# Jobs ordered by their longest way to the end, and score banks lent to projections and feed-forward tiles

## What was changed

Three things, in both schedules:

- The numbers set by hand (`urgency`, `ranks`, `first_rank`, `second_rank`) and the rule that kept values matmuls together are gone. The rank of a job is now its tail: the longest way by cost and lag from its start to the end, through what follows it and through its own stream.
- The three score banks are appended to the list of slots. Jobs marked `early` (projections, transposes into the stacks, the first 16 feed-forward tiles) may take them until the first scores job is scheduled. The first three scores wait for whoever had their bank last. Pieces are not `early`.
- The order of the rotary chunks goes from (0, 3, 1, 2) to (1, 3, 0, 2). The latent order stays.

```diff
-PLACES = (0, 3, 1, 2)
+PLACES = (1, 3, 0, 2)
...
+    def tails(self):
...
+        tail, ready = {}, [key for key in self.jobs if not open_for[key]]
+        while ready:
+            key = ready.pop()
+            engine, ns = self.jobs[key][:2]
+            way = 0.0
+            for later in after[key]:
+                other = self.jobs[later][0]
+                way = max(way, tail[later] + (0 if other == engine else self.LAG.get((engine, other), 150) + self.lands[key]))
+            tail[key] = ns + way
...
+        if key in self.opens and self.filled[self.slots + self.opens[key]] is not None:
+            by = self.freed_by[self.filled[self.slots + self.opens[key]]]
+            if by not in self.done:
+                return None
+            at = max(at, self.done[by] + self.LAG[self.jobs[by][0], "PE"])
         if holds:
             free = []
-            for n in range(self.slots):
+            for n in range(self.slots + (self.spare if key in self.early and not self.scoring else 0)):
...
-                rank = urgency[name]
-                if engine == "PE" and mode and key[0] in tiled:
-                    rank = -1
+                rank = -tail[key]
...
+            if key in self.opens:
+                self.scoring = True
+                self.prior[key] = self.filled[self.slots + self.opens[key]]
...
-    urgency.update({"stack": 0, "stack_half": 0, "round": 4, "turn_w_PE": 7, "turn_w_ACT": 7, "turn_w_DVE": 7, "scale_w": 1,
-                    "piece": 3, "read": 2, "sums": 3.9, "values": 4, "scores": 5, "exp": 2, "add": 0.5})
...
-    urgency.update({"piece": 3, "read": 2, "values": 4, "scores": 5, "exp": 2})
-    for t in range(TILES + len(units)):
-        for engine in ("PE", "DVE", "ACT", "POOL", "SP"):
-            urgency[f"tile{t}_{engine}"] = (att.first_rank if t < TILES else att.second_rank) + t / 100
...
-        slots = [ps(f"ps_slot{i}", [P, CH]) for i in range(att.slots)]
+        slots = [ps(f"ps_slot{i}", [P, CH]) for i in range(att.slots)] + ps_s
...
                     wait(pe, probs_ready, number - SCORE_BANKS + 1)
+                    if number < SCORE_BANKS and schedule.prior[op] is not None:
+                        wait_freed(pe, schedule.prior[op])
```

More of the change, by code:

```diff
@@ L61, with __init__ @@
 class Attention:
-    def __init__(self, name, heads, dim, dt, parts, pairs, kv_groups, value_cols, scale, queries, slots, probs_slots, buffers, places, first_rank=0, second_rank=0, ranks=()):
+    def __init__(self, name, heads, dim, dt, parts, pairs, kv_groups, value_cols, scale, queries, slots, probs_slots, buffers, places):
         self.name, self.heads, self.dim, self.dt, self.parts, self.pairs = name, heads, dim, dt, parts, pairs
@@ L74, in __init__ @@
         self.slots, self.probs_slots, self.buffers = slots, probs_slots, buffers
-        self.first_rank, self.second_rank, self.ranks, self.chunk_order = first_rank, second_rank, dict(ranks), list(places)
+        self.chunk_order = list(places)
         self.sums_apart = value_cols == 32
@@ L116, in pieces @@
         return found
-PLACES = (0, 3, 1, 2)
+PLACES = (1, 3, 0, 2)
 LATENT_PLACES = (0, 1, 3, 2)
-LATENT = Attention("latent", 8, 32, F32R, 2, [(0, 0), (1, 0), (0, 1)], 2, 32, 128 ** -0.5, T, 3, 4, 2, LATENT_PLACES, ranks={"values": 6})
-ROTARY = Attention("rotary", 16, 16, BF16, 3, [(0, 0), (0, 1), (0, 2), (1, 0), (1, 1), (2, 0)], 1, 16, 0.25, OWN, 4, 4, CHUNKS, PLACES, 0, 6, {"values": 6})
+LATENT = Attention("latent", 8, 32, F32R, 2, [(0, 0), (1, 0), (0, 1)], 2, 32, 128 ** -0.5, T, 3, 4, 2, LATENT_PLACES)
+ROTARY = Attention("rotary", 16, 16, BF16, 3, [(0, 0), (0, 1), (0, 2), (1, 0), (1, 1), (2, 0)], 1, 16, 0.25, OWN, 4, 4, CHUNKS, PLACES)
 class Plan:
@@ L131, with __init__ @@
            ("ACT", "ACT"): 110, ("PE", "PE"): 0}
-    def __init__(self, slots):
-        self.slots = slots
+    def __init__(self, slots, spare):
+        self.slots, self.spare = slots, spare
+        self.early = set()
         self.jobs, self.streams = {}, {}
@@ L139, in __init__, with job @@
         self.open_at, self.warm = {}, {}
-    def job(self, stream, engine, key, ns, follows=(), holds=False, frees=None, port=False, lands=0):
+    def job(self, stream, engine, key, ns, follows=(), holds=False, frees=None, port=False, lands=0, early=False):
         self.jobs[key] = (engine, ns, tuple(follows), holds, port)
         self.lands[key] = lands
+        if early:
+            self.early.add(key)
         self.streams.setdefault(stream, []).append(key)
@@ L150, in job @@
             self.freed_by[frees] = key
+    def tails(self):
+        after, open_for = {key: [] for key in self.jobs}, {key: 0 for key in self.jobs}
+        for keys in self.streams.values():
+            for key, later in zip(keys, keys[1:]):
+                after[key].append(later)
+                open_for[key] += 1
+        for later, job in self.jobs.items():
+            for key in job[2]:
+                after[key].append(later)
+                open_for[key] += 1
+        before = {key: list(job[2]) for key, job in self.jobs.items()}
+        for keys in self.streams.values():
+            for key, later in zip(keys, keys[1:]):
+                before[later].append(key)
+        tail, ready = {}, [key for key in self.jobs if not open_for[key]]
[7 more added lines that the diff above has]
+            tail[key] = ns + way
+            for first in before[key]:
+                open_for[first] -= 1
+                if not open_for[first]:
+                    ready.append(first)
+        return tail
     def begin(self, key, engine_free, port_free):
@@ L176, in begin, with run @@
         return at, where
-    def run(self, urgency, tiled=(), switch=90, stall=80, table=1300):
+    def run(self, banks, tiled=(), switch=90, stall=80, table=1300):
         free = {"PE": 0.0, "DVE": 0.0, "ACT": 0.0, "POOL": 0.0, "SP": 0.0, "IN": 0.0}
         port_free = ("DVE", 0.0)
-        self.filled = [None] * self.slots
+        self.filled = [None] * (self.slots + self.spare)
+        self.opens = {("scores", *bank): n for n, bank in enumerate(banks[:SCORE_BANKS])}
+        self.scoring = False
+        tail = self.tails()
         mode, loaded = False, "exp"
@@ L234, in run, with opened @@
         return max(self.done.values())
+    def opened(self, key):
+        return self.done[self.freed_by[self.prior[key]]] + 230 if self.prior[key] else 0.0
     def keep_warm(self, share, start=0.0, window=3400, column=230):
@@ L258, in plan_latent @@
 def plan_latent(att):
-    p = Plan(att.slots)
+    p = Plan(att.slots, SCORE_BANKS)
     units, steps = att.units, att.steps
@@ L284, in project @@
         for k in range(DC):
-            p.job(f"project{c}_PE", "PE", ("turn_x", c, k), 440, [("normalize", c)], holds=True)
+            p.job(f"project{c}_PE", "PE", ("turn_x", c, k), 440, [("normalize", c)], holds=True, early=True)
             p.job(f"project{c}_ACT", "ACT", ("from", "turn_x", c, k), 600, [("turn_x", c, k)] + earlier("query", c - 1, DC - 1) + earlier("key", c - 1) + earlier("value", c - 1),
                   frees=("turn_x", c, k))
-        p.job(f"project{c}_PE", "PE", ("key", c), 1720, [("from", "turn_x", c, DC - 1)], holds=True)
+        p.job(f"project{c}_PE", "PE", ("key", c), 1720, [("from", "turn_x", c, DC - 1)], holds=True, early=True)
         p.job(f"project{c}_ACT", "ACT", ("high_k", c), 600, [("key", c)] + earlier("stack_keys", c - 2))
@@ L293, in project @@
         for m in range(DC):
[L294 removed]
+            p.job(f"project{c}_PE", "PE", ("query", c, m), 1720, [("from", "turn_x", c, DC - 1), ("from", "absorb", 0)], holds=True, early=True)
             p.job(f"project{c}_ACT", "ACT", ("high_q", c, m), 600, [("query", c, m)] + earlier("stack", c - 2))
             p.job(f"project{c}_DVE", "DVE", ("from", "query", c, m), 710, [("high_q", c, m)], frees=("query", c, m))
[L297 removed]
+        p.job(f"project{c}_PE", "PE", ("value", c), 900, [("from", "turn_x", c, DC - 1)], holds=True, early=True)
         p.job(f"project{c}_ACT", "ACT", ("from", "value", c), 500, [("value", c)], frees=("value", c))
@@ L387, in plan_latent @@
                 p.job("divide", "POOL", ("divide", u), 1300, [("spread", u), ("keep", u)], port=True)
-    urgency = {name: 0 for name in p.streams}
-    urgency.update({"stack": 0, "stack_half": 0, "round": 4, "turn_w_PE": 7, "turn_w_ACT": 7, "turn_w_DVE": 7, "scale_w": 1,
-                    "piece": 3, "read": 2, "sums": 3.9, "values": 4, "scores": 5, "exp": 2, "add": 0.5})
-    for c in range(CHUNKS):
-        urgency.update({f"project{c}_{engine}": 1 for engine in ("PE", "DVE", "ACT")})
-    urgency.update(att.ranks)
     p.added = added
     p.banks = banks
-    p.finish = p.run(urgency, ("values", "sums"))
+    p.finish = p.run(banks, ("values", "sums"))
     for n, bank in enumerate(banks):
-        p.open_at[("scores", *bank)] = p.done[("exp", *banks[n - SCORE_BANKS])] + 230 if n >= SCORE_BANKS else 0.0
```

(29 more changed lines are left out.)

8 lines of the change are left out of this document (4 added, 4 removed).

## The program it belongs to

```python
x = x + _L0_attn_a_ref(_layernorm(x), wq, wk_down, wv_down, wk_up, wv_up, wo)   # causal softmax
x = x + _L0_ffn_ref(_layernorm(x), w_gate, w_up, w_down)
x = x + _L0_attn_b_ref(_layernorm(x), Wq, bq, Wk, bk, Wv, bv, Wo, bo)           # rotary, causal softmax
x = x + _L0_ffn_ref(_layernorm(x), w_gate, w_up, w_down)

def _L0_ffn_ref(x, w_gate, w_up, w_down):
    gate = fp4_linear(x, w_gate)          # fp4_quant_dequant of x and of w, then x @ w.T
    y = fp4_linear(x, w_up)
    return fp4_linear(silu(gate) * y, w_down)
```

## Where the time went without the edit

| what | before |
|---|---|
| median of 3 runs | 796.78 us (793.87 to 799.14) |
| the profiled execution, its slowest core | 797.47 us, span 795.7 us |
| PE busy | 737.4 us (93%) |
| DVE busy | 566.1 us (71%) |
| ACT busy | 364.5 us (46%) |
| POOL busy | 280.4 us (35%) |
| PE, useless matmuls, L923 in `ps_slot` | 31.1 us, 94 of them |
| PE, useless matmuls, L1575 in `ps_slot` | 44.0 us, 143 of them |

### One profiled run, no edit

How to read it: one execution, slowest core, us unless ns; L and a number is a source line. 1 busy time by engine, 2 the same in 40 slices (tenths; PEclk the granted TensorE clock), 3 DMA queues, 4 the chain that set the end, 5 groups by cost and what they waited for, 6 DMA issues and landing times.

```text
span 795.7 us, 13351 instructions; the slowest of 8 cores (780.6 to 795.7 us)
## 1 busy us (share of the span) xinstructions
PE 737.4 (93%) x4180; PEld 415.6 (52%) x4180; DVE 566.1 (71%) x1416; ACT 364.5 (46%) x763; POOL 280.4 (35%) x307
## 2 busy tenths in 40 slices
PE   8789979998999999999888898999799999999987
PEld 4345535554545445443666777778443233444554
DVE  2237678889999999600599999997538999934443
ACT  3242505540655556675233444545324046677611
POOL 5121006560876886768422325233310000001110
PEclk9899997999999999999999999999959999999999
DMA  8450070013000000000120000000100000000010
GB/s 243 95 120 21 9 198 15 2 31 78 1 2 3 15 2 15 2 16 1 43 37 1 1 1 1 1 1 2 27 0 3 14 1 3 2 15 15 7 28 7
DMA packets 22302, 21.50 MB, mean 27 GB/s; under 512 B 8634, under 2 KB 16828, under 8 KB 22204
## 3 DMA queue, kind: packets, MB, share of 16 engines
q1 hardware_dynamic: 20988, 18.28, 9.2%
q0 software_dynamic: 768, 1.57, 0.8%
q10 hardware_dynamic: 480, 0.79, 0.5%
HBM read 11.29 MB, written 0.62 MB: 15 GB/s over the span
## 4 chain that ended last, share of the span: by engine, by line
PE 25%; DVE 13%; issue 7%; ACT 4%; POOL 2%; POOLq 0%; ACTq 0%; DVEq 0%
PE rotary_ps_slot L1733 5%; PE rotary_ps_out L1694 4%; PE rotary_ps_slot L1750 3%; DVE rotary_piece_max L2017 3%; PE rotary_ps_slot L1652 3%; PE rotary_ps_scores L1676 3%; ACT rotary_probs L1784 3%; DVE rotary_h_work L2094 2%; PE rotary_ps_slot L1575 1%; DVE rotary_h_source L2115 1%; PE rotary_ps_slot L1618 1%; PE rotary_ps_slot L1742 1%; PE rotary_ps_slot L1606 1%; POOL rotary_quantized L1957 1%; DVE rotary_tile_shift L2070 1%
## 5 line engine op out<-in xcount | busy, mean ns | idle before, releaser
L1174 ACT ACTIVATE latent_probs<-latent_ps_scores 128x512 f32<-128x512 f32 (+1 forms) x320 | 146.9, 548 | 149.0 <-PE latent_ps_scores L1034 90.5
L1259 POOL TENSOR_TENSOR latent_both<-latent_probs 128x512 f32<-128x512 f32 (+2 forms) x144 | 156.9, 1115 | 78.4 <-ACT latent_probs L1174 77.8
L1319 DVE TENSOR_REDUCE latent_piece_max<-latent_ps_slot 128x1 f32<-128x512 f32 x192 | 118.5, 678 | 10.9 <-PE latent_ps_slot L990 10.7
L990 PE MATMUL latent_ps_slot<-latent_k_stack,latent_q_stack 96*128 96x512 f32 (+3 forms) x320 | 121.9, 424 | 3.5 <-DVE latent_piece_max L1323 1.3
L1034 PE MATMUL latent_ps_scores<-latent_q_stack,latent_k_stack 98*128 98x512 f32 (+1 forms) x320 | 114.7, 404 | 1.7 <-ACT latent_probs L1174 1.4
L1784 ACT ACTIVATE rotary_probs<-rotary_ps_scores 128x512 f32<-128x512 f32 (+3 forms) x160 | 71.8, 557 | 63.7 <-PE rotary_ps_scores L1676 50.6
L990 PEld LDWEIGHTS latent_ps_slot<-latent_k_stack,latent_q_stack 96*128 96x128 f32 x320 | 58.2, 192 | 45.2 <-issue 20.4
L1034 PEld LDWEIGHTS latent_ps_scores<-latent_q_stack,latent_k_stack 98*128 98x128 f32 x320 | 61.2, 193 | 25.4 <-ACT latent_probs L1174 11.9
L1058 PE MATMUL latent_ps_out<-latent_probs,latent_v_tiles 128*32 128x512 f32 (+3 forms) x640 | 68.0, 543 | 0.5 <-ACT latent_probs L1174 0.4
L1323 DVE CUSTOM_DVE_ANT_0 latent_ps_slot<-latent_ps_slot,future_q 128x128 f32<-128x128 f32 (+3 forms) x128 | 59.5, 513 | 11.1 <-PE latent_ps_slot L990 10.7
L2017 DVE TENSOR_REDUCE rotary_piece_max<-rotary_ps_slot 128x1 f32<-128x512 f32 x96 | 58.0, 676 | 5.0 <-PE rotary_ps_slot L1652 4.9
(11 more groups left out here) (198 smaller groups left out, 1166.9 us busy)
## 6 DMA issues: line engine op xcount, KB each, us to landing
latent_q_stack<-w_gate_up_T_high SPq DMA_DIRECT2D x28, 128.0 KB, 2.4
x_tok<-in_x SPq DMA_DIRECT2D x4, 512.0 KB, 8.9
latent_q_stack<-w_gate_up_T_low SPq DMA_DIRECT2D x14, 128.0 KB, 2.4
latent_inverse_all<-latent_inverse SPq DMA_DIRECT2D x28, 64.0 KB, 2.0
latent_k_stack<-latent_k_part POOLq DMA_DIRECT2D x24, 64.0 KB, 2.0
raw_gu<-in_w_gu SPq DMA_DIRECT2D x1, 1408.0 KB, 9.3
latent_probs<-in_wqT_a SPq DMA_DIRECT2D x1, 1024.0 KB, 10.0
latent_probs<-in_wo_a SPq DMA_DIRECT2D x1, 1024.0 KB, 8.2
```

The source lines that it names most:

```text
L990: nc.tensor.matmul(out[:, 0:w], stacks.q[0:MROW, u % att.ring, row * P:(row + 1) * P], stacks.k[0:MROW, g % att.kv_groups, c * CH:c * CH + ...
L1174: nc.scalar.activation(probs[:, s % att.probs_slots, bank, off:], ps_s[number % SCORE_BANKS][:, off:], ACT.Exp, scale=att.scale).then_inc( ...
L1259: nc.gpsimd.tensor_tensor(both[:, a % SUM_BUFFERS, bank, off:], probs[:, 2 * pair % att.probs_slots, bank, off:], probs[:, (2 * pair + 1) ...
L1319: nc.vector.reduce_max(piece_max[:, u, row, c:c + 1], scored, AX_X).then_inc(slot_read, 1)
```

## Forecast, written ahead of the run

The prediction took TensorE to bound most of both stages, with VectorE full in part of the rotary stage. It summed 5 us (slots) and 8 us (chunk order) to about 13 us less: 784 us, range 764 to 800 us.

## On the chip

Change in run time: -4.9%.

The kernel takes 757.73 us (median of 10 runs) where the kernel before took 796.33 us in the same sessions: the ratio is 0.9514, 95% interval 0.9498 to 0.953. Some executions of both kernels were disturbed (up to 823.82 and 850.41 us); the ratio leaves them out.

The account below looks back on a forecast made before the run.

Parts of the forecast that it names:

- All three slots are full at the start of the latent stage: First 35 us of the latent stage: full slots stop TensorE; six places until scores begin should remove about 5 us.
- the strongest way to a slower time: Rotary stage: tail ranks put chunk 1's extra reads among feed-forward tiles, chunk 3 begins some 10 us later; about 807 us.
- More slots bring little in the rotary stage: Rotary feed-forward tiles from 400 to 566 us: VectorE holds them, so more slots bring little there.
- Chunk 1 ahead of chunk 3: Rotary stage, 600 to 640 us: with chunk 1 first, 8 us of useful work move under VectorE's reads.

## Review

### Why the prediction fell short: VectorE's early work, not TensorE's waits

The forecast was 784 us, 13 us less than before; the time is 757.73 us, 38.6 us less. The direction was right, the size was a third, and the time lies outside the range of 764 to 800 us. Of the 38.6 us, some 10 come with the chunk order alone, for which the forecast had a reason; the rest came by a way that it did not have, and there the right direction is luck.

The main cause of the outcome: ranks by the longest way and lent banks, together, let VectorE do more of its reading of scores early. In the latent stage VectorE had done 76.3 us of work by 140 us before and 90.2 us after; its last read came at 309.7 instead of 328.1 us; the stage ended 50 us behind it, where it had been 53 us, at 359.6 instead of 381.0 us (medians of the eight cores). What the order does was shown by a run that put back one thing, the projections of chunks 2 and 3 ahead of the pieces of chunk 0 and of all else that could begin with them: VectorE's work by 140 us fell to 82.2 us, the last read moved to 322.1 us and the stage to 371.7 us.

That VectorE, and not TensorE, sets the pace behind 140 us is argued and not shown. Both are full there, and TensorE too did more early: from 100 to 140 us it worked 39.27 instead of 33.83 us, at a granted clock of 1.00 instead of 0.88 (core 5). For VectorE speaks who waited from 200 to 305 us on that core: the weight loads of pieces for VectorE's reads 8.2 us before and 13.6 us after, VectorE for pieces only 3.1 and 3.7 us.

- **All three slots are full at the start of the latent stage, and lending the banks removes about 5 us of waits.** This is the step that failed: beside the new chunk order, lent banks and new ranks together were worth 29.2 us (786.92 to 757.73 us). The waits for a slot did go (1.42, 1.42 and 2.69 us), though 13 useless matmuls and a wait of 0.76 us stand in a part of their place, but they were the wrong thing to add up. With lent banks and the old ranks the stage gained 2.0 us (381.0 to 379.0 us), with the new ranks and no lent banks 6.8 us (374.2 us), with both 21.4 us. TensorE's waits price what TensorE does next; VectorE stood waiting for pieces until the projections were through. The profile before had this, in the windows of core 5 (the third busy time is VectorE's): it worked 6.48 us from 40 to 60 us, and 37 to 39 of each 40 us from 160 to 320 us.

```profile
40.00:60.00 20.00, 17.86 (x76) 9.96 (x75) 6.48 (x22) 7.98 (x15) 5.94 (x12) 0.91 0.51 119
160.00:200.00 40.00, 37.71 (x215) 19.61 (x213) 36.95 (x85) 11.83 (x28) 14.31 (x16) 1.00 0.22 54
200.00:240.00 40.00, 38.88 (x219) 19.60 (x219) 37.23 (x79) 23.87 (x48) 31.42 (x27) 1.00 0.01 1
240.00:280.00 40.00, 39.28 (x266) 20.56 (x265) 37.89 (x86) 22.76 (x50) 28.58 (x28) 1.00 0.03 9
280.00:320.00 40.00, 39.58 (x279) 21.03 (x281) 38.76 (x91) 24.41 (x53) 29.44 (x28) 1.00 0.04 9
```

- **The new ranks had no term in the sum.** They stood only in what the prediction named as the strongest way to a slower time, and were put at nothing in the sum. Without them the change takes 770.37 us instead of 757.73 us: 19.4 us more in the latent stage (379.0 against 359.6 us), 5.2 us less in the rotary stage (385.5 against 390.7 us).
- **More slots bring little in the rotary stage, as its feed-forward tiles are held by VectorE.** Wrong. Behind the new chunk order and with the old ranks, the lent banks shortened the rotary stage from 399.1 to 385.5 us. VectorE was indeed full from 400 to 520 us (37.86 to 38.93 of each 40 us, core 5), but not in the transition behind it, and there the freed slots seem to have given it pieces to read: by 240 us of the stage it had done 221.3 us of work with the lent banks and 208.4 us without, and its last read came at 291.7 instead of 306.1 us of the stage.
- **Chunk 1 ahead of chunk 3 moves 8 us of useful work under VectorE's reads.** This step held in kind, and its size only in part. With the chunk order alone, useless matmuls in the 40 us of the reads fell from 14.80 to 7.06 us (core 5) and the kernel took 786.92 us instead of 797.3 us. A part of the 10 us goes with the clock, and was not separated: the three cores whose granted clock had been 0.70 in the transition gained 11 to 13 us, the other five, at 0.95, 3 to 4 us. Without the fall of the clock the step was thus worth about half of the 8 us. In the whole change those useless matmuls fell only to 11.23 us, and beside the other two parts the order is worth 4 us (761.89 to 757.73 us).
- **The slower way, chunk 1's reads delaying chunk 3, did not come.** VectorE took them in the 34 us of the transition, 25.51 us of work instead of 15.56 us, with the chunk order alone.
- **The parts were taken as a sum.** From the chunk order alone, ranks took 3.2 us (783.67 us, within the spread of the two kernels' runs), lent banks 16.6 us (770.37 us), both 29.2 us (757.73 us). So about 9 us exist only with both. In the latent stage the ranks ask for pieces early, and without more places the projections that must feed VectorE later are pushed back: its work from 100 to 140 us fell from 31.95 us before to 25.68 us there, and rose to 37.02 us with both (core 5).

The Trainium skill, "Perfetto Trace Analysis", section "Optimization Strategy", says that in kernels with multiple regimes performance "may be improved by interleaving those regimes", and that a gap that repeats on the engine that should be saturated can mean too little SBUF or PSUM for the next tile. The trace agrees: projections interleaved with reads were worth 12.1 us of the latent stage in the change (371.7 to 359.6 us), and the order needed the places (6.8 us of the stage without them, 21.4 us with them); VectorE's work in the transition of the rotary stage rose from 22.35 to 32.64 of 40 us with them (core 2, both with the new chunk order and the old ranks).

### What to carry to other kernels

Where a later stretch is full on one engine, look at when that engine begins to be full, not at the waits of the busiest engine before it: add up its work up to that moment, and price a change of order by what it adds there. This is a rough price: in four runs that moved early work the latent stage moved by 0.3 to 1.5 times what VectorE's work by 140 us did. Order and buffers are not two terms of a sum; an order that asks for work early needs the places to keep the next work coming, so price the pair. And count what a rank moves before calling it a tie-break: here the ranks were worth 12.6 us beside the lent banks.

### What the runs showed of the hardware

One thing was not expected: the cores are split after the change. Cores 0, 3, 5 and 7 need 394 to 396 us for the rotary stage, cores 1, 2, 4 and 6 384 to 387 us, and the slowest core is the metric. The kernel before was split too (409.5 to 411.9 us on cores 4, 5 and 6, 402.0 to 403.6 us on the others). Windows of 550 to 560 us, first core 5, then core 1:

```profile
550.00:560.00 10.00, 10.00 (x35) 4.25 (x34) 2.81 (x8) 1.21 (x2) 0.72 (x1) 0.50 0.01 2
```

```profile
550.00:560.00 10.00, 9.69 (x70) 5.31 (x62) 4.60 (x16) 5.11 (x11) 2.87 (x6) 1.00 0.01 2
```

Just before, TensorE had stood idle for 3.1 us on both (to 546.1 us on core 5, to 543.3 us on core 1) until VectorE read the next piece; VectorE itself stood 2.65 and 2.63 us in its order for the `rstd` of GpSimd. On core 5 the granted clock then stayed at 0.50, the lower of its two levels, 1.2 GHz, until about 565 us, and the 16 matmuls of the query projection took 3.64 us:

```profile
552.94 3.64 PE L1644 MATMUL rotary_ps_scores<-rotary_wq,rotary_xn_T 128*32 128x512 f32 x16
```

On core 1 the clock was back at its higher level, 2.4 GHz, by then, and the same 16 matmuls took half:

```profile
548.91 1.92 PE L1644 MATMUL rotary_ps_scores<-rotary_wq,rotary_xn_T 128*32 128x512 f32 x16
```

The Trainium skill, "TensorE: Matmul & The Clock Gate", section "What's actually happening", says that a gate passes either half or all of the array's clock pulses by how busy the array was of late; the trace agrees, with 3.64 against 1.92 us. That the low clock is what parts the cores by 9 us was not tried by itself. The kernel with the chunk order alone (398.7 to 399.6 us) and the kernel without the tails (384.4 to 386.6 us) had no such split, and the clock of the latter was 1.00 in every 20 us from 500 to 620 us on cores 0 and 4.
